# Adaptive-norm block with attention and 16 experts on one core: term stores on three DMA queues, row-maximum parts made on GpSimd, inverse sums one step earlier

## The chip, the cores and the metric

One core of one Trainium2 chip runs the whole program. The time is the device time of one execution in microseconds (us). Engines: PE is TensorE, DVE is VectorE, ACT is ScalarE, POOL is GpSimd, SP is SyncE, which here only issues DMAs; PEq, SPq and POOLq are the instruction queues of those engines.

## The reference

```
h = layernorm(x) * (1 + ca) + sa                       # x: 1024 x 256
q = (h Wq' + bq) / 4;  k = h Wk' + bk;  v = h Wv' + bv  # 16 heads of 16 columns
scores = q k' - slope[head] * |i - j|                  # 1024 x 1024 for each head
x = x + ga * (softmax(scores) v Wo' + bo)
h = layernorm(x) * (1 + cb) + sb
out = x + gb * sum over the top 4 of 16 experts of weight * (silu(h G) * (h U)) D
```

The modulations sa, ca, ga, sb, cb, gb come from a small product; ga and gb are kept at least 0.25 in size, with their sign.

## The kernel before, in words

The program has four stages: load and project; a loop over the heads; the output projection, second norm and routing; 47 expert tiles of 128 tokens each, and the weighted sum.

**Parts and terms.** Queries and keys are float32 and are split into three bfloat16 parts (`qk_part`: first, second, third). Scores are one bfloat16 matmul over stacked rows: six products of parts ("terms" 0 to 5, 16 rows each, `Q_PARTS`, `K_PARTS`), 24 rows for the distance bias, and two rows for the row maximum (`m_row`), which is subtracted inside the matmul. The first four terms need parts one and two alone, terms 4 and 5 need a third part. The stacked rows are put together by way of DRAM: SP stores the parts into `q_rows`, `k_rows` and `al_rows`, and loads a head's rows into `q_st`, `k_st` (`load_st`, `load_al`) and, for the maxima, into `qx`, `kx` (`load_max`, terms 0 to 3). Column half f=0 holds heads 0 to 7, half f=1 heads 8 to 15 (`HT` = 8). `store_head` stores terms 0 to 3 of heads 0 and 1, `store_terms(0)` terms 4 and 5 of those, `store_terms(1)` all six terms of heads 2 to 7 (12 DMAs of 192 KB), `store_terms(2)` all six of heads 8 to 15 (12 DMAs of 256 KB). These are issued at line 477, the loads of a head at 483 and 484 (maxima), 490, 492 and 498 (scores).

**The loop.** Every engine runs the same `step(c)` for c = -2 to 15, each in its own written order, with semaphores between them. In step c, PE computes the transposed scores of head c (line 1374, and 1378 for the bias of an own tile), the sum of probabilities times values (`sum_pv`, line 1392), and, one or two heads ahead, the plain scores whose row maximum DVE takes (line 1359, `row_max` at 1016). DVE also adds the own-tile bias (`own_tile`, 1027). ACT takes the exponentials (660), empties a head's result (`evac_o`, 673) and copies the transposed maxima of head c+1 out of PSUM as bfloat16 (`part_rows`, 680). DVE subtracts that copy from the maxima in PSUM (`rest_rows`, 1033) after its second pair of row maxima, and signals `m_done`. SP then places the two rows (`place_rows`, 532). The first `sum_pv` of a step writes the PSUM bank from which the maxima are read, and waits for `m_done` of head c+1. POOL stages the values (772), makes the bias tiles `bias_d` (765) and `bias_t` (759), and from c = 1 on loads one expert's weights in each step (842, 844), into the space of the early tiles, among them `qk_part`; before the first of these it waits for all stores. In step 0 SP issues `store_terms(2)` and waits for it before anything of step 1.

**The end of the loop.** The results of heads 0 to 13 go by way of DRAM (`store_o`, 525). In step 14 POOL's `join_heads` loads the sums and the results; DVE inverts the sums in step 15 (`invert_sums`, 1038); POOL stores the inverses and loads them spread over partitions; DVE multiplies (`normalise`, 1050). Heads 14 and 15 are merged on the chip (`merge_o` on PE at 1411, `normalise_last` on DVE at 1043). PE starts the output projection (`project_o`, 1417), turns the last two heads (1430), DVE copies (1058), and the projection goes on.

Of the kernel before, what the change touches and what calls it, by code (L numbers as in the profile page):

```python
# [17 lines left out]
P = 128  # L18
# [33 lines left out]
H_ACT = 3  # L52
N_PROJ = {(-2, 1): 2, (-2, 2): 2, (-2, 3): 2, (-1, 0): 2}
# [54 lines left out]
def adaln_block(nc, a, out):  # L108
    with ExitStack() as ctx:
# [91 lines left out]
        mx = sb("mx", [P, 2, NT])  # L201
        m_row = sb("m_row", [NT, R_M, P], BF16)
# [102 lines left out]
        qk_stored = [sem(f"qk_stored{n}") for n in range(3)]  # L305
        mx_in = [sem(f"mx_in{s}") for s in range(2)]
# [13 lines left out]
        m_part = sem("m_part")  # L320
# [117 lines left out]

        @block.sync
        def _(sp):  # L440
# [32 lines left out]
            def store_terms(n, f, first, last, terms):  # L473

                for w, (rows, parts) in enumerate(((q_rows, Q_PARTS), (k_rows, K_PARTS))):
                    for g in terms:
                        sp.dma_start(rows[first:last, D * g:D * g + D, :],  # L477
                                     qk_part[D * first - P * f:D * last - P * f, w, f, parts[g], :]).then_inc(qk_stored[n], 16)
# [30 lines left out]
            store_terms(0, 0, 0, 2, (4, 5))  # L509
# [63 lines left out]
        def _(act):  # L573
# [66 lines left out]
            for g in range(4):  # L640
                act.wait_ge(pe_group, V0 + g + 1)
                act.copy(v_all[:, 2 * g:2 * g + 2, :].rearrange("p t e -> p (t e)"), ps[:, bank_of[V0 + g], :]).then_inc(act_evac, 1)
            make_bias_t(1)
            call_table(ACT.Exp)
            for n in range(4, 8):
                evac_qk(n, Q1 + n - 4, (n - 4) // 2, 1, n % 2)
                if n > 4:
                    second_part(n - 1, (n - 5) // 2, 1, (n - 1) % 2)
            second_part(7, 1, 1, 1)
            def step(c):  # L650
# [899 lines left out]
```

## Time and profile before

| | us |
|---|---|
| median of 3 runs | 526.02 (525.6 to 528.59) |
| profiled execution | 523.35 |
| its span | 521.5 |
| PE busy in the span | 407.5 |
| DVE, ACT, POOL busy | 292.6, 239.6, 271.8 |

The profile shows one execution. Its own time is 1.85 us over its span and 2.67 us under the median. The views used are: the busy times; the chain of waits (what each instruction of the path that ended last was released by); the instructions of one engine in order of time; and the busy times, granted TensorE clock, DMA share and rate of chosen stretches.

### The profile page before, as it was taken

The page shows a single profiled execution, that of the slowest core. Times are in us where ns is not written, and L with a number is a line of the kernel's source. Part 1 is how long each engine was busy: PE and PEld are TensorE (multiplying, and loading weights), DVE is VectorE, ACT ScalarE, POOL GpSimd, SP SyncE. Part 2 cuts the span into 40 slices and gives each one's busy share as a digit, 9 for nine tenths or more (in the row PEclk, how much of TensorE's full clock was granted, in tenths as well). Part 3 has the DMA queues.
Part 4 walks back from the last instruction along what each step waited for, and adds up shares of the span by engine and source line. Part 5 has one row for each costly group of instructions (what it writes and reads, how often), then busy time and mean ns, then how long its engine had stood idle before and what let it go on. Part 6 is the DMA issues. An engine that isn't in the chain of part 4 may idle for free.

```text
span 521.5 us, 8465 instructions
## 1 busy us (share of the span) xinstructions
PE 407.5 (78%) x2558; PEld 219.4 (42%) x2560; DVE 292.6 (56%) x690; ACT 239.6 (46%) x502; POOL 271.8 (52%) x247
## 2 busy tenths in 40 slices
PE   3999219829888888888889867178999999999700
PEld 1774003313333333333333456135666666666400
DVE  3857615726777777778775136863343343434255
ACT  1367314616666666666667725103333333333211
POOL 5578953056666666666622400024676767776422
PEclk8699656968999999999999978559999999999955
DMA  7536432563544554555443552002222222233084
GB/s 230 221 66 208 166 121 77 193 197 102 147 147 147 145 147 146 149 146 142 139 137 118 129 127 81 1 14 67 85 84 88 72 75 81 80 87 66 0 266 136
DMA packets 37807, 63.00 MB, mean 121 GB/s; under 512 B 7281, under 2 KB 20007, under 8 KB 37774
## 3 DMA queue, kind: packets, MB, share of 16 engines
q1 hardware_dynamic: 27358, 38.22, 23.6%
q0 software_dynamic: 9872, 23.84, 16.5%
q10 hardware_dynamic: 544, 0.53, 0.3%
q8 instruction: 18, 0.29, 0.2%
q14 instruction: 15, 0.12, 0.1%
HBM read 46.44 MB, written 18.01 MB: 124 GB/s over the span
## 4 chain that ended last, share of the span: by engine, by line
PE 54%; DMA 12%; DVE 12%; SPq 9%; issue 7%; ACT 5%; POOL 0%; POOLq 0%; DVEq 0%
PE ps L1511 14%; PE ps L1374 9%; PE ps L1392 8%; PE ps L1521 8%; SPq L477 5%; DMA k_rows<-w_gu 4%; PE ps L1359 4%; ACT probs L660 4%; PE ps L1502 2%; PE ps L1378 2%; PE ps L1495 2%; DVE x_sb L1206 2%; DMA x_sb<-in_x 2%; DMA hT<-inv_rows 2%; DMA qx<-z_rows 1%
## 5 line engine op out<-in xcount | busy, mean ns | idle before, releaser
L1016 DVE CUSTOM_DVE_ANT_0 junk<-ps,bias_t 128x1024 bf16<-128x1024 f32 x128 | 155.3, 1219 | 55.1 <-PE ps L1359 55.0
L660 ACT ACTIVATE probs<-ps 128x512 f32<-128x512 f32 x256 | 140.7, 601 | 94.0 <-DVE ps L1027 63.2
L1374 PE MATMUL ps<-q_st,k_st 122*128 122x512 bf16 x256 | 84.8, 400 | 27.6 <-DMA q_st<-m_row 24.7
L1392 PE MATMUL ps<-probs,v_st 128*32 128x256 f32 x1024 | 70.8, 395 | 18.9 <-issue 18.2
L894 POOL DMA_INDIRECT probs<-xn_rows,bias_t x47 | 48.0, 1022 | 62.1 <-DVE bias_t L1177 48.1
L1511 PE MATMUL ps<-w_gu,probs 128*128 x188 | 80.4, 550 | 0.0
L759 POOL TENSOR_SCALAR bias_t<-dist,slopes 128x1920 f32<-128x1920 f32 x13 | 66.7, 5130 | 5.9 <-DVE mx L1016 5.5
L901 POOL DMA_INDIRECT z_rows<-probs,bias_t x47 | 48.0, 1021 | 37.0 <-DVE probs L1198 20.2
L1191 DVE TENSOR_TENSOR probs<-probs,ps 128x224 f32<-128x224 f32 x47 | 18.2, 387 | 79.9 <-ACT probs L727 79.9
L1374 PEld LDWEIGHTS ps<-q_st,k_st 122*128 122x128 bf16 x256 | 21.5, 99 | 85.8 <-issue 57.2
L772 POOL COPY v_st<-v_all 128x128 f32<-128x128 f32 x16 | 4.6, 290 | 85.4 <-PE ps L1392 85.2
L1521 PE MATMUL ps<-w_dn,probs 112*128 x188 | 48.4, 380 | 0.4 <-ACT probs L722 0.4
L1392 PEld LDWEIGHTS ps<-probs,v_st 128*32 128x32 f32 x1024 | 28.4, 111 | 47.9 <-issue 34.2
L1359 PE MATMUL ps<-kx,qx 64*128 64x512 bf16 x256 | 41.7, 399 | 6.3 <-DVE mx L1016 5.2
L716 ACT ACTIVATE probs<-ps,modc 128x128 f32<-128x128 f32 x47 | 21.5, 457 | 52.4 <-PE ps L1495 52.4
L1521 PEld LDWEIGHTS ps<-w_dn,probs 112*128 112x128 f32 x188 | 35.5, 189 | 20.2 <-issue 17.6
L1027 DVE TENSOR_TENSOR ps<-ps,bias_d 128x128 f32<-128x128 f32 x64 | 18.9, 295 | 39.4 <-PE ps L1374 39.4
L727 ACT ACTIVATE probs<-ps 128x224 f32<-128x224 f32 x47 | 16.8, 357 | 51.6 <-PE ps L1511 51.6
L1511 PEld LDWEIGHTS ps<-w_gu,probs 128*128 128x128 f32 x188 | 31.8, 189 | 18.6 <-issue 17.5
L1378 PEld LDWEIGHTS ps<-bias_d,ident 128*128 128x128 f32 x128 | 25.8, 202 | 4.4 <-issue 1.0
L1378 PE MATMUL ps<-bias_d,ident 128*128 128x128 f32 x128 | 25.5, 280 | 0.0
L1198 DVE TENSOR_TENSOR probs<-ps,gates 128x256 f32<-128x256 f32 x47 | 19.9, 424 | 6.4 <-PE ps L1521 3.8
(196 smaller groups left out, 481.7 us busy)
## 6 DMA issues: line engine op xcount, KB each, us to landing
k_st<-k_rows SPq DMA_DIRECT2D x32, 192.0 KB, 3.1
qx<-q_rows SPq DMA_DIRECT2D x32, 128.0 KB, 2.7
w_gu<-in_gate_proj POOLq DMA_DIRECT2D x16, 224.0 KB, 4.1
w_gu<-in_up_proj POOLq DMA_DIRECT2D x16, 224.0 KB, 4.4
w_dn<-in_down_proj POOLq DMA_DIRECT2D x16, 224.0 KB, 4.7
q_st<-q_rows SPq DMA_DIRECT2D x16, 192.0 KB, 2.6
kx<-k_rows SPq DMA_DIRECT2D x32, 64.0 KB, 2.5
os_rows<-o_sb SPq DMA_DIRECT2D x14, 128.0 KB
```

The costliest lines, as they stand in the source:

```text
L477: sp.dma_start(rows[first:last, D * g:D * g + D, :], qk_part[D * first - P * f:D * last - P * f, w, f, parts[g], :]).then_inc(qk_stored[n] ...
L660: act.activation(probs[:, j % 4, CH * ch:CH * ch + CH], ps_st[(NU * c + u) % 3], ACT.Exp).then_inc(exp_done, 1)
L759: pool.tensor_scalar(bias_t[:, h % 2, :], dist[:], slopes[:, h:h + 1], None, ALU.mult).then_inc(bias_p_done, 1)
L894: pool.indirect_dma_start(xg[:, n % 4, :], None, xn_rows, bass.IndirectOffsetOnAxis(ap=tab_i[:, n, 0:1].bitcast(U32), axis=0), bounds_chec ...
L901: pool.indirect_dma_start(z_rows, bass.IndirectOffsetOnAxis(ap=tab_i[:, n, 1:2].bitcast(U32), axis=0), y_sb[:, n % 4, :], None, bounds_che ...
L1016: dve.tensor_tensor_reduce(junk[:, n % 2, :], ps_max[n % 2].rearrange("p b n -> p (b n)"), bias_t[:, g % 2, off:off + T], 1.0, -3.0e38, AL ...
L1359: last = pe.matmul(ps_max[n % 2][:, r, :], qx[k, s, q * P:q * P + P], kx[k, s, :], start=True, stop=True)
L1374: last = pe.matmul(ps_st[n % 3], k_st[0:R_ALL, ch, s, j * P:j * P + P], q_st[0:R_ALL, s, CH * ch:CH * ch + CH], start=True, stop=not own)
L1378: last = pe.matmul(ps_st[n % 3][:, t * P:t * P + P], ident[:], bias_d[:, c % D_SLOTS, :], start=False, stop=True)
L1392: last = pe.matmul(ps_o[32 * g:32 * g + 32], v_st[:, c % 2, j, :], probs[:, j % 4, QG * g:QG * g + QG], start=(j == 0), stop=(j == NT - 1))
L1511: last = pe.matmul(ps[:, 2 + c % 2, 0:2 * INTER], xT[:, c % 2, kk, :], w_gu[:, bass.ds(e, 1), kk, :].rearrange("p x n -> p (x n)"), start= ...
L1521: last = pe.matmul(ps[:, 6 + c % 2, 0:E], hidT[0:IH, c % 2, kk, :], w_dn[0:IH, bass.ds(e2, 1), kk, :].rearrange("p x n -> p (x n)"), start ...
```

## The change

- `store_terms(1)` is split. Terms 0 to 3 of heads 2 to 7 (8 DMAs) are issued from ACT's queue, two after each of its four copies of the values; terms 4 and 5 (4 DMAs) stay on SP, after `load_max(2)` in step -1. `store_terms(2)` (12 DMAs) goes to POOL's queue, four in each of steps 0, 1 and 2. SP waits for them before it loads what they hold.
- SP's order: `load_al(0)` now stands before `load_st(1)`; `store_o(13)` ahead of `load_st(15)` in step 14.
- ACT copies the maxima as float32 (`m_f`, signal `m_copied`); POOL makes both bfloat16 parts from the copy (`split_rows`); DVE's `rest_rows` is gone. `sum_pv` waits for `m_copied`.
- POOL's gate work (eight instructions, lines 827 to 837) moves from before the loop into steps 3 to 6. The expert loads begin in step 7: one a step to step 12, three a step in steps 13 to 15, and the last behind the loop; in each step they stand after `bias_t`, and in step 14 after `join_heads`.
- `invert_sums` moves from step 15 to the end of step 14, `normalise` into the end of step 15, `merge_o(14)` and `normalise_last(14)` one pair earlier, and `merge_o(15)` behind the first three projections.

```diff
+        def store_term(eng, w, f, first, last, g):
+            rows, part = ((q_rows, Q_PARTS[g]), (k_rows, K_PARTS[g]))[w]
+            return eng.dma_start(rows[first:last, D * g:D * g + D, :],
+                                 qk_part[D * first - P * f:D * last - P * f, w, f, part, :])
...                                                    # sync
-            store_terms(0, 0, 0, 2, (4, 5))
+            store_terms(0, 0, 2, (4, 5))
...
             load_st(0)
-            load_st(1)
-            store_terms(1, 0, 2, HT, range(6))
             sp.wait_ge(al_stored, 16)
             load_al(0)
+            load_st(1)
             load_al(1)
-            sp.wait_ge(qk_stored[1], 16 * 12)
...
             def step(c):
+                if c == H - 2:
+                    store_o(c - 1)
                 if 2 <= c + 1 < H:
+                    if c == 1:
+                        sp.wait_ge(qk_stored[1], 16 * 4)
+                    if c + 1 == HT:
+                        sp.wait_ge(qk_stored[2], 16 * 12)
                     sp.wait_ge(st_ready, NU * c)
                     load_st(c + 1)
                     load_al(c + 1)
-                if 0 <= c - 1 < H_LOOP:
+                if 0 <= c - 1 < H_LOOP - 1:
                     store_o(c - 1)
                 if 0 <= c + 1 < H:
                     place_rows(c + 1)
                 if 2 <= c + 3 < H:
+                    if c == -1:
+                        sp.wait_ge(qk_terms, 16 * 8)
+                    if c + 3 == HT:
+                        sp.wait_ge(qk_stored[2], 16 * 12)
                     sp.wait_ge(max_used, NT * c + 2 * NT)
                     load_max(c + 3)
-                if c == 0:
-                    sp.wait_ge(qk_split, 8)
-                    store_terms(2, 1, HT, H, range(6))
-                    sp.wait_ge(qk_stored[2], 16 * 12)
+                if c == -1:
+                    sp.wait_ge(qk_split, 4)
+                    store_terms(1, 2, HT, (4, 5))
...                                                    # scalar
             for g in range(4):
                 act.wait_ge(pe_group, V0 + g + 1)
                 act.copy(v_all[:, 2 * g:2 * g + 2, :].rearrange("p t e -> p (t e)"), ps[:, bank_of[V0 + g], :]).then_inc(act_evac, 1)
+                act.wait_ge(qk_second, 4)
+                for w in range(2):
+                    store_term(act, w, 0, 2, HT, g).then_inc(qk_terms, 16)
...
             def part_rows(g):
                 act.wait_ge(mT_ready, g + 1)
                 if g >= 1:
-                    act.wait_ge(m_in, 16 * R_M * g)
-                act.copy(m_row[:, 0, :], ps_m).then_inc(m_part, 1)
+                    act.wait_ge(m_done, g)
+                act.copy(m_f[:], ps_m).then_inc(m_copied, 1)
+            part_rows(0)
+            second_part(6, 1, 1, 0)
...                                                    # gpsimd
+            def split_rows(g):
+                pool.wait_ge(m_copied, g + 1)
+                if g >= 1:
+                    pool.wait_ge(m_in, 16 * R_M * g)
+                link(pool.tensor_copy(m_row[:, 0, :], m_f[:]))
+                pool.tensor_tensor(m_row[:, 1, :], m_f[:], m_row[:, 0, :], ALU.subtract).then_inc(m_done, 1)
+            split_rows(0)
             third_part(7, 1, 1, 1)
...                                                    # gpsimd, step(c), after stage_v and make_bias_d
+                if 1 <= c + 1 < H:
+                    split_rows(c + 1)
+                if 0 <= c and c + 3 < H:
+                    make_bias_p(c + 3)
+                if 0 <= c < 3:
+                    pool.wait_ge(qk_split, 8)
+                    for w in range(2):
+                        for g in (2 * c, 2 * c + 1):
+                            store_term(pool, w, 1, HT, H, g).then_inc(qk_stored[2], 16)
+                if c == 3:
+                    gate_signs()
...
-                if c >= 1:
-                    load_expert(c - 1)
-                if 0 <= c and c + 3 < H:
-                    make_bias_p(c + 3)
                 if c == H - 2:
                     join_heads()
+                for n in range(first_expert(c), first_expert(c + 1)):
+                    load_expert(n)
+
+            def first_expert(c):
+                return max(0, min(c, H - 3) - C_EXP) + max(0, c - H + 3) * 3
...                                                    # vector, step(c), pair p
-                    if p == 1 and 0 <= c + 1 < H:
-                        rest_rows(c + 1)
-                    if c == H - 1 and p == 1:
+                    if c == H - 2 and p == 3:
                         invert_sums()
+                    if c == H - 1 and p == 2:
+                        normalise_last(H - 2)
                     if c == H - 1 and p == 3:
-                        normalise_last(H - 2)
+                        dve.wait_ge(att_in, 16 * 4)
+                        normalise(slice(0, P), 0)
+                        normalise(slice(0, P - 2 * D), 1)
...                                                    # tensor
-                    if c == H - 1 and p == 2:
+                    if c == H - 1 and p == 1:
                         merge_o(H - 2)
...
-                    pe.wait_ge(m_done, min(H, c + 2))
+                    pe.wait_ge(m_copied, min(H, c + 2))
...
-            merge_o(H - 1)
             pe.wait_ge(wo_done, 1)
             pe.wait_ge(att_done, 1)
             for t in range(3):
                 project_o(t, 0)
+            merge_o(H - 1)
```

## Rows read from the trace of the kernel before

**Rows 1.** The chain of waits, 30 to 125 us: start, length, what.

```profile
43.03 5.57 DMA k_rows<-w_gu
54.70 2.01 SPq L477
65.57 6.89 DMA k_rows<-w_gu
98.95 7.22 DMA k_rows<-w_gu
```

**Rows 2.** SP's queue in order of time: start, length, line, issue, count.

```profile
43.72 0.39 SPq L512 DMA_DIRECT2D al_rows<-w_gu  x1
72.48 1.41 SPq L532 DMA_DIRECT2D q_st<-m_row  x2
107.50 1.57 SPq L498 DMA_DIRECT2D k_st<-al_rows  x2
```

**Rows 3.** Stretches: start:end, length, busy of each engine, granted clock, DMA share, GB/s.

```profile
56.00:72.00 16.00, 2.22 (x8) 0.44 (x8) 5.17 (x10) 1.30 (x2) 15.21 (x11) 0.53 0.39 146
88.00:104.00 16.00, 14.53 (x135) 6.18 (x131) 12.03 (x25) 10.31 (x21) 0.87 (x2) 1.00 0.52 188
143.80:157.10 13.30, 11.83 (x107) 5.04 (x106) 10.49 (x22) 9.06 (x19) 8.11 (x6) 1.00 0.49 144
300.00:308.00 8.00, 3.94 (x25) 2.79 (x26) 2.77 (x4) 2.02 (x4) 0.51 (x1) 0.68 0.91 203
```

**Rows 4.** PE in order of time; in brackets the idle time before, and its releaser.

```profile
75.02 1.44 PE L1374 MATMUL ps<-q_st,k_st 122*128 122x512 bf16 x3 [14.34 <-DMA q_st<-m_row]
115.88 1.44 PE L1374 MATMUL ps<-q_st,k_st 122*128 122x512 bf16 x3 [10.39 <-DMA q_st<-m_row]
131.26 0.82 PE L1374 MATMUL ps<-q_st,k_st 122*128 122x512 bf16 x3
268.30 0.39 PE L1378 MATMUL ps<-bias_d,ident 128*128 128x128 f32 x2
270.06 1.07 PE L1392 MATMUL ps<-probs,v_st 128*32 128x256 f32 x16 [1.37 <-issue]
```

**Rows 5.** DVE and ACT before that matmul of 270.06 us.

```profile
267.86 0.24 ACT L680 CAST m_row<-ps 8x128 bf16<-8x128 f32 x1
269.68 0.27 DVE L1033 TENSOR_TENSOR m_row<-ps,m_row 8x128 bf16<-8x128 f32 x1
271.82 1.23 DVE L1016 CUSTOM_DVE_ANT_0 junk<-ps,bias_t 128x1024 bf16<-128x1024 f32 x1 [1.86 <-PE ps L1359]
```

**Rows 6.** The costliest groups of the page: busy, mean ns, idle before and its releaser.

```profile
L1392 PE MATMUL ps<-probs,v_st 128*32 128x256 f32 x1024 | 70.8, 395 | 18.9 <-issue 18.2
```

**Rows 7.** ACT in order of time: results emptied in steps 2, 3; last value copy.

```profile
119.68 0.37 ACT L673 COPY o_sb<-ps 128x256 f32<-128x256 f32 x1 [1.69 <-PE ps L1392]
133.60 0.38 ACT L673 COPY o_sb<-ps 128x256 f32<-128x256 f32 x1
41.43 0.58 ACT L642 COPY v_all<-ps 128x512 f32<-128x512 f32 x1 [1.14 <-PE ps L1274]
```

**Rows 8.** POOL's groups by line: busy us, mean ns.

```profile
L759 POOL TENSOR_SCALAR bias_t<-dist,slopes 128x1920 f32<-128x1920 f32 x13 | 66.7, 5130 | 5.9 <-DVE mx L1016 5.5
L842 POOL DMA_DIRECT2D w_gu<-in_gate_proj x16 | 12.3, 771 | 11.9 <-DMA k_rows<-w_gu 11.9
L772 POOL COPY v_st<-v_all 128x128 f32<-128x128 f32 x16 | 4.6, 290 | 85.4 <-PE ps L1392 85.2 <-POOL v_all L811 0.2
L837 POOL TENSOR_TENSOR x_sb<-x_sb,o_bias 128x2048 f32<-128x2048 f32 x1 | 4.5, 4492 | 0.1
```

**Rows 9.** The chain of waits around the end of the loop.

```profile
291.74 0.86 DVE sum_c L1038
295.68 8.72 DMA hT<-inv_rows
```

**Rows 10.** DVE in order of time at the end of step 14.

```profile
288.88 0.30 DVE L1027 TENSOR_TENSOR ps<-ps,bias_d 128x128 f32<-128x128 f32 x1 [2.18 <-PE ps L1374]
```

More of the change, by code:

```diff
@@ L52 @@
 H_ACT = 3
+C_EXP = 7
 N_PROJ = {(-2, 1): 2, (-2, 2): 2, (-2, 3): 2, (-1, 0): 2}
@@ L201, in adaln_block @@
         mx = sb("mx", [P, 2, NT])
+        m_f = sb("m_f", [NT, P])
         m_row = sb("m_row", [NT, R_M, P], BF16)
@@ L305, in adaln_block @@
         qk_stored = [sem(f"qk_stored{n}") for n in range(3)]
+        qk_terms = sem("qk_terms")
         mx_in = [sem(f"mx_in{s}") for s in range(2)]
@@ L319, in adaln_block @@
         mT_ready = sem("mT_ready")
-        m_part = sem("m_part")
+        m_copied = sem("m_copied")
         m_done = sem("m_done")
@@ L471, in store_head, with store_terms @@
                                  src).then_inc(qk_head[h], 16)
-            def store_terms(n, f, first, last, terms):
-                for w, (rows, parts) in enumerate(((q_rows, Q_PARTS), (k_rows, K_PARTS))):
+            def store_terms(n, first, last, terms):
+                for w in range(2):
                     for g in terms:
-                        sp.dma_start(rows[first:last, D * g:D * g + D, :],
-                                     qk_part[D * first - P * f:D * last - P * f, w, f, parts[g], :]).then_inc(qk_stored[n], 16)
+                        store_term(sp, w, 0, first, last, g).then_inc(qk_stored[n], 16)
             def load_max(g):
@@ L646, in _, with part_rows @@
                 evac_qk(n, Q1 + n - 4, (n - 4) // 2, 1, n % 2)
-                if n > 4:
+                if 4 < n < 7:
                     second_part(n - 1, (n - 5) // 2, 1, (n - 1) % 2)
+            def part_rows(g):
+                act.wait_ge(mT_ready, g + 1)
+                if g >= 1:
[3 more added lines that the diff above has]
+            second_part(6, 1, 1, 0)
             second_part(7, 1, 1, 1)
@@ L663, in step @@
                         evac_o(c - 1)
-                    if u == 3 and 0 <= c + 1 < H:
+                    if u == 3 and 1 <= c + 1 < H:
                         part_rows(c + 1)
@@ L866, in step @@
                     make_bias_d(c + 3)
-                if c == 1:
+                if 1 <= c + 1 < H:
[4 more added lines that the diff above has]
+                    pool.wait_ge(qk_split, 8)
+                    for w in range(2):
+                        for g in (2 * c, 2 * c + 1):
+                            store_term(pool, w, 1, HT, H, g).then_inc(qk_stored[2], 16)
+                if c == 3:
+                    gate_signs()
+                if c == 4:
+                    gate_sizes()
+                if c == 5:
+                    gate_output()
+                if c == 6:
+                    add_o_bias()
+                if c == C_EXP:
                     for h in range(2):
@@ L871, in step @@
                     for n in range(3):
-                        pool.wait_ge(qk_stored[n], 16 * (4, 12, 12)[n])
+                        pool.wait_ge(qk_stored[n], 16 * (4, 4, 12)[n])
+                    pool.wait_ge(qk_terms, 16 * 8)
                     pool.wait_ge(al_stored, 16)
@@ L1028, in own_tile @@
                                   ALU.add).then_inc(own_done, 1)
-            def rest_rows(g):
-                dve.wait_ge(m_part, g + 1)
-                dve.tensor_tensor(m_row[:, 1, :], ps_m, m_row[:, 0, :], ALU.subtract).then_inc(m_done, 1)
             def invert_sums():
@@ L1052, in _ @@
             steps(step)
-            dve.wait_ge(att_in, 16 * 4)
-            normalise(slice(0, P), 0)
-            normalise(slice(0, P - 2 * D), 1)
             normalise_last(H - 1)
```

30 lines of the change are left out of this document (16 added, 14 removed).

## The prediction

> **What bounds the kernel now.** I read the chain of waits first. Outside the expert tiles it leaves the engines at three places. The first is ahead of head 0. SP waits 5.57 us for the term stores of heads 0 and 1, then spends 1 to 2 us on each of twelve more issues and 6.89 us on their landing [rows 1], so the maximum rows of head 0 are placed only at 72.48 [rows 2], and PE, which has nothing else, stands idle for 14.34 us [rows 4]. The second is ahead of head 2: the twelve stores of the upper half, issued from 85.8 us on, end in a wait of 7.22 us [rows 1], and PE idles 10.39 us [rows 4]. The third is the join at the end of the loop, a DMA of 8.72 us before the output projection [rows 9].
>
> The stretches say what the steady loop is. A step takes 13.30 us, of which PE is busy 11.83, DVE 10.49, ACT 9.06 and POOL 8.11, at a granted clock of 1.00 [rows 3]: PE is nearest to being the bound, yet 1.47 us are missing. PE in order of time has them in one place, 1.37 us before the first sum of probabilities times values [rows 4], with "issue" as releaser, so the profile names nobody. The code names `m_done` there. DVE's subtraction ends at 269.95 and the matmul starts at 270.06 [rows 4, 5]: it is the subtraction, queued behind a row maximum, that releases PE. The group of that line has 18.2 us of such idle time [rows 6], 14 waits: 0.58 in step 0, 1.37 in step 1, 1.10 in step 2 and eleven times 1.37 in steps 3 to 13.
>
> **The loop's wait.** With `m_copied` in its place, PE is released by ACT's copy, which ends at 267.86 + 0.24 = 268.10, 1.96 us ahead of the matmul [rows 4, 5]. PE is free at 268.30 + 0.39 = 268.69 [rows 4], so the wait is gone whole. What is late next? The following plain scores need DVE. It was idle 1.86 us before the next row maximum at 271.82 [rows 5]; with all of PE 1.37 earlier it would start at 270.45, and it is free at 269.68, as its subtraction is gone. So DVE follows, and a step becomes 13.30 - 1.37 = 11.93, with PE at 99%. The gain lies between 0.6 us a step (if DVE's 10.49 and waits for exponentials leave twice the present slack) and 1.37; I take 1.37, since every engine behind that point waits for PE. Thirteen steps give 17.8 us (steps 1 to 13; step 0's 0.58 I leave out, its pace is set by loads).
>
> POOL gets two instructions of 8x128 in each step. None of that kind is in the trace; the nearest is the copy at 0.29 [rows 8]; below it I take nothing, above it the 0.6 of the 128x128 bias tile. At 0.29 its step is 0.29 + 0.60 + 0.58 + 5.13 = 6.6 us, with three expert issues at 0.77, 0.73, 0.68 it is 8.8 [rows 8], both under 11.93. The rows are ready about 0.8 us after ACT's copy, at 268.9, which is before DVE's 269.95, so `place_rows` is not later. The four term stores in steps 0 to 2 (some 0.77 each, 3.1 us) and the gate work in steps 3 to 6 (at most 0.7 + 4.49 = 5.2 us, step 6 [rows 8]) make 9.7 and 11.8 us. Step 6 is nearly full, and may run a little into step 7, where the values staged are wanted a step later: nothing. If that cover failed, it would be 5.2 us once.
>
> **Ahead of head 2.** SP no longer stores or waits in step 0; head 2's rows are loaded as in any other step, some 3 us before use. The 10.39 us of idle time go. After it the granted clock is 0.50 until about 121 us, so step 2 is slower: results are emptied at 119.68 and 133.60, 13.92 apart instead of 13.30, and the first of these comes 3.80 after the step's first matmul at 115.88 against 2.34 in step 3, whose first is at 131.26 [rows 4, 7]: 0.6 + 1.5 = 2.1 us. Together 12.5 us. The bounds are 8 (if the stores from POOL's queue delay the loads of head 2 by half a landing) and 13.
>
> **Ahead of head 0.** Twelve issues from 52.4 on and the landing behind them, to 65.57 + 6.89 = 72.46 [rows 1], go from in front of `place_rows(0)`. What replaces them? The chain becomes: term stores of heads 0 and 1 (43.03 + 5.57 = 48.6 [rows 1]), `al_rows` stored (issued 43.72 [rows 2], 9.1 us to landing, 52.8), two `load_al` at 1.57 [rows 2] and one `load_st` at 1.25, so 4.4 us, rows placed in 1.41 [rows 2], 1.1 more to PE's start. Unhindered, SP would place at 57.2 and head 0 start at 59.7. POOL's split rows then come last: ACT's copy at 57.5 (below) and some 2 us of POOL's queue make 59.5, and head 0 starts at 59.5 + 1.4 + 1.1 = 62.0: a gain of 13.0 us at most against 75.02 [rows 4]. But eight of the stores now run from ACT's queue between 36.8 and 52. While SP's stores ran, 146 GB/s moved with a DMA share of only 0.39, and 188 GB/s at 0.52 in the second batch [rows 3]: a few engines work at their rate while the rest stand idle, and a store of 192 KB takes 1.3 us however it is queued. Eight take 10.5 us on those engines. The small stores of heads 0 and 1 and `al_rows` need these too. Wholly in front, they push 52.8 to 63.3 and head 0 to 70.2, a gain of 4.8. About 3 us of the ten are done by 43.0, when SP's begin; the other 7.3 come in front: 60.1, and head 0 at 67.0. I take 8.0 us.
>
> The Trainium skill ("DMA: Bandwidth & Descriptors", "Issuing engines are not separate DMA queues") says that DMAs of all issuing engines share the same 16 DMA engines, and that another issuer saves issue time alone. By that rule this term would be the lower one, 4.8; the share of 0.39 in the trace agrees that the issuer is not what limits these stores.
>
> The price on ACT: its last value copy ends at 42.0 [rows 7]. Eight issues at 0.7, half of it in the 1.14 us gaps, put it 2.3 us later; at the 2.01 of a blocked issue [rows 1] it is 7 us. The projections of the upper half then come to ACT that much later; head 0's copied maxima move from 55.1 to 57.5 or 62. SP wants them at 64.5, so the first costs nothing. Moving the gate work away frees POOL from 56.5 to 71; nothing there waits for it, so nothing is gained either.
>
> **The end.** `invert_sums` can start behind DVE's last own tile of step 14, at 289.2 [rows 10] instead of 291.74 [rows 9]: 2.5 us earlier. The landing of the inverses has 8.72 us [rows 9] with experts behind it; there are more now, so I keep it: 301.9. `normalise` then lets PE go 2.5 us sooner. `merge_o(15)` moves behind three projections and its 0.7 us and DVE's 0.5 no longer hide: the turning starts as early as before plus about 0.7. I take 1.8 us; bounds are -1 (landing at 203 GB/s [rows 3] shared with seven experts, 4.7 MB) and 6 (inverses in before the loop ends). `store_o(13)` ahead of `load_st(15)` moves that load from 277.2 to 280.9; it lands by 287, head 15 wants it at 289.9: nothing. Seven experts at 203 GB/s take 23 us, from 294.5 to 318; PE wants them at about 350: nothing.
>
> **The sum.** 17.8 + 12.5 + 8.0 + 1.8 = 40.1. From the profiled execution, 523.35, it gives 483.3; from the median, which is 2.67 higher, 485.9. I forecast 484.5.
>
> **Rivals.**
> - *The loop gives half* (0.15). The wait is replaced by one for an exponential or a row maximum. At 0.6 a step the loop gives 7.8, and the time is 494.5. For it: DVE would be at 10.22 of 11.93, 86% of a step, and every exponential of an own tile waits for it. Against it: its idle 1.86 us just behind the wait [rows 5].
> - *The front gives nothing* (0.17). ACT is blocked at issue (2.01 each), head 0's maxima come at 62 or later and the stores contend: gain 0 instead of 8 gives 492.5.
> - *The front gives all* (0.12). The stores on ACT end before SP's begin to matter: 13.0 instead of 8.0 gives 479.5.
> - *Slower than before* (0.02). POOL becomes the bound through the new split, place: between `bias_d` and `bias_t` in each step. To undo the gains of 22.3 us elsewhere, fourteen steps must be 1.6 us longer than 13.30, 14.9 us; POOL's 6.0 without the split leaves 8.9 us for two tiny instructions. At 9.7 us for the pair the step is 15.7 and the time 537. It decides from 4.5 us an instruction; rows of 0.29 speak against it [rows 8].
> - *No change* (0.01): gains in the loop given back in full by a later stage.
>
> **The numbers.** The forecast has 0.53. The range of 474 to 497 holds the rivals of both neighbouring kinds; below lie the upper bounds of all terms together (50 us), above them two rivals at once. A difference under 1% could not be told from none. Faster by over 1%: 0.97; within: 0.01; slower: 0.02.
>
> **What would show it.** PE's idle time at line 1374 behind `q_st<-m_row`: no second entry, and a first of 5 to 8 us. No "issue" time at the `sum_pv` line and a step of 11.9 to 12.0 us. ACT's value copies 2 us apart and more. `sum_c` inverted under 290 on the old scale, 2.5 us before. It would be wrong if a step stays over 12.5, if SP's queue waits long for `qk_terms`, or if PE waits for experts before the first tile.

## The result, and the profile after

The changed kernel takes 486.63 us (median of ten runs, 481.73 to 492.69) where the kernel before, in runs beside it, takes 527.48 (524.00 to 529.49): a ratio of 0.918, with a 95% interval of 0.9141 to 0.922. (Every ratio here leaves out executions more than 1.5% above the fastest of their kernel; the medians and ranges keep them.) The forecast was 484.5, the range 474 to 497, and faster. One term of its sum had the wrong sign, though, and a gain that it did not name stood in for it.

The changed kernel was run once more beside the experiments (`after_again`: 487.3, 483.94 to 491.73, ratio 0.9266, 0.9194 to 0.9337). Its profiled execution took 483.94 us, that of the first set 489.14; the one of 483.94 is compared with the 523.35 of before, since both lie low in their ranges.

PE's waits, `after_again`: line, releaser, us in total, times, longest.

```profile
PE ps L1529 <- DVE probs L1221: 6.9, 1, 6.9
PE ps L1430 <- DMA q_st<-m_row: 6.1, 1, 6.1
...
PE ps L1473 <- DVE attT L1109: 2.9, 1, 2.9
PE ps L1415 <- DMA kx<-k_rows: 2.9, 3, 1.9
```

One wait for `q_st<-m_row` is left of two: ahead of head 2 nothing is waited for. PE in order of time, and the groups of engines by line (busy, mean ns, idle before), the same kernel:

```profile
68.23 1.44 PE L1430 MATMUL ps<-q_st,k_st 122*128 122x512 bf16 x3 [6.06 <-DMA q_st<-m_row]
71.27 1.03 PE L1415 MATMUL ps<-kx,qx 64*128 64x512 bf16 x4 [0.75 <-DMA kx<-k_rows]
...
145.93 1.07 PE L1448 MATMUL ps<-probs,v_st 128*32 128x256 f32 x16
...
L1448 PE MATMUL ps<-probs,v_st 128*32 128x256 f32 x1024 | 68.8, 386 | 0.7 <-ACT probs L689 0.7
L850 POOL CAST m_row<-m_f 8x128 bf16<-8x128 f32 x16 | 4.5, 279 | 21.7 <-ACT m_f L673 21.7
L851 POOL TENSOR_TENSOR m_row<-m_f,m_row 8x128 bf16<-8x128 f32 x16 | 6.7, 419 | 1.4
```

Head 0 starts at 68.23 instead of 75.02 [rows 4]. The sum of probabilities times values, with 18.2 us of "issue" ahead of it before [rows 6], has no such time left (its 0.7 us are a wait for an exponential), and the matmul of 145.93 starts with no wait at all. POOL pays 0.28 and 0.42 us for the new pair.

The stretches: start:end, length, busy of PE, its weight loads, DVE, ACT and POOL, granted clock, DMA share, GB/s.

```profile
68.00:76.00 8.00, 7.02 (x35) 2.98 (x37) 4.00 (x8) 3.92 (x9) 2.95 (x3) 0.57 0.41 117
76.00:88.00 12.00, 11.90 (x109) 4.96 (x105) 10.30 (x20) 9.00 (x19) 8.18 (x10) 1.00 0.70 173
144.00:155.86 11.86, 11.76 (x108) 4.96 (x107) 10.30 (x21) 8.95 (x20) 10.85 (x7) 1.00 0.35 98
280.00:290.00 10.00, 8.21 (x40) 8.10 (x38) 4.31 (x32) 3.04 (x4) 0.00 (x0) 0.50 0.16 56
```

A step takes 11.86 us and PE is busy for 11.76 of it, 99%; POOL's 10.85 in this one include gate work, and over 190 to 201.86 us it is at 8.81. The stretch of 76 to 88 has the full clock of 2.4 GHz; before, the first 13 us after head 0's start were at the half one:

```profile
75.00:88.00 13.00, 11.45 (x56) 4.08 (x56) 6.86 (x14) 6.17 (x12) 5.12 (x1) 0.51 0.26 66
```

Cut at events that both traces have, the ledger of the two profiled executions is:

| stretch | before | after_again | gain | forecast |
|---|---|---|---|---|
| start to head 0's first matmul | 75.02 | 68.23 | 6.8 | 8.0 |
| to ACT's emptying of head 0's result | 19.43 | 16.20 | 3.2 | 0 |
| to that of head 15's | 206.9 | 175.8 | 31.1 | 30.3 |
| to the first gather of the expert tiles | 47.27 | 48.54 | -1.3 | 1.8 |
| to the end of the span | 172.9 | 173.3 | -0.4 | 0 |
| span | 521.5 | 482.1 | 39.4 | 40.1 |

### The profile page after: what moved, and what is told of

It is laid out like the page before. It is cut to its first block, busy times and chain, and to the rows that moved or that the text cites. A ratio compares the mean times of both kernels' runs of the same rounds, so it can differ in the third digit from the quotient of the medians.

```text
span 487.3 us, 8500 instructions
## 1 busy us (share of the span) xinstructions
PE 405.9 (83%) x2558; PEld 220.9 (45%) x2560; DVE 289.9 (59%) x674; ACT 238.1 (49%) x502; POOL 290.1 (60%) x291
## 4 chain that ended last, share of the span: by engine, by line
PE 59%; DMA 13%; DVE 11%; SPq 6%; ACT 4%; issue 4%; POOL 0%; POOLq 0%; DVEq 0%
PE ps L1567 15%; PE ps L1430 10%; PE ps L1577 8%; PE ps L1448 8%; PE ps L1415 5%; ACT probs L689 3%; PE ps L1558 3%; DMA al_rows<-w_gu 3%; PE ps L1434 2%; PE ps L1551 2%; DVE x_sb L1262 2%; DMA x_sb<-in_x 2%; DMA kx<-k_rows 2%; DMA hT<-inv_rows 2%; SPq L506 2%
## 5 line engine op out<-in xcount | busy, mean ns | idle before, releaser
L689 ACT ACTIVATE probs<-ps 128x512 f32<-128x512 f32 x256 | 139.1, 601 | 53.3 <-DVE ps L1091 42.4
L1430 PE MATMUL ps<-q_st,k_st 122*128 122x512 bf16 x256 | 83.2, 392 | 9.7 <-DMA q_st<-m_row 6.9
L1567 PE MATMUL ps<-w_gu,probs 128*128 x188 | 81.4, 556 | 0.0
L963 POOL DMA_INDIRECT z_rows<-probs,bias_t x47 | 48.1, 1024 | 37.5 <-DVE probs L1254 19.2
L1448 PE MATMUL ps<-probs,v_st 128*32 128x256 f32 x1024 | 69.4, 389 | 0.7 <-ACT probs L689 0.7
L1247 DVE TENSOR_TENSOR probs<-probs,ps 128x224 f32<-128x224 f32 x47 | 18.2, 388 | 81.0 <-ACT probs L749 81.0
L1415 PE MATMUL ps<-kx,qx 64*128 64x512 bf16 x256 | 40.7, 390 | 9.8 <-DMA kx<-k_rows 5.1
L1448 PEld LDWEIGHTS ps<-probs,v_st 128*32 128x32 f32 x1024 | 26.9, 110 | 27.5 <-issue 12.2
L1415 PEld LDWEIGHTS ps<-kx,qx 64*128 64x128 bf16 x256 | 11.0, 93 | 30.5 <-DVE mx L1080 10.1
```

What stands on the lines that cost most here:

```text
L689: act.activation(probs[:, j % 4, CH * ch:CH * ch + CH], ps_st[(NU * c + u) % 3], ACT.Exp).then_inc(exp_done, 1)
L963: pool.indirect_dma_start(z_rows, bass.IndirectOffsetOnAxis(ap=tab_i[:, n, 1:2].bitcast(U32), axis=0), y_sb[:, n % 4, :], None, bounds_che ...
L1415: last = pe.matmul(ps_max[n % 2][:, r, :], qx[k, s, q * P:q * P + P], kx[k, s, :], start=True, stop=True)
L1430: last = pe.matmul(ps_st[n % 3], k_st[0:R_ALL, ch, s, j * P:j * P + P], q_st[0:R_ALL, s, CH * ch:CH * ch + CH], start=True, stop=not own)
L1448: last = pe.matmul(ps_o[32 * g:32 * g + 32], v_st[:, c % 2, j, :], probs[:, j % 4, QG * g:QG * g + QG], start=(j == 0), stop=(j == NT - 1))
L1567: last = pe.matmul(ps[:, 2 + c % 2, 0:2 * INTER], xT[:, c % 2, kk, :], w_gu[:, bass.ds(e, 1), kk, :].rearrange("p x n -> p (x n)"), start= ...
```

## The experiments

Each kernel is the changed one with the edit shown. Those of one group ran on one chip and share their runs of the kernel before, whose medians were 528.36 (with `after_again`, `loop_back`, `split_dve`, `spread`), 529.65 (with `split_thirds` to `end_back`) and 527.47 us (the rest).

### The changed kernel again

> The changed kernel once more, unchanged, since the profiled execution was one of its longer ones (489.14 us against 481.7 to 488.6 for others). If the 2.65 us that the stretch from the last head's result to the first gather is longer than before belong to that execution, a shorter one shows the stretch at 47.3 us or under; if they belong to the change (seven experts still landing), it stays at 49.9. Time 482 to 488.

The stretch from the last result to the first gather took 48.54 us, between the two values expected. The eight profiles of kernels with the changed order at the end have it at 48.54 to 51.73, 50.3 in the mean; the kernel before and the five that undo this order, in whole or in part, have 46.25 to 49.78, 47.5 in the mean. So the loss belongs to the change and not to one execution. That landing experts cause it is not shown.

### The loop's part undone

```diff
-                    act.wait_ge(m_done, g)
-                act.copy(m_f[:], ps_m).then_inc(m_copied, 1)
+                    act.wait_ge(m_in, 16 * R_M * g)
+                act.copy(m_row[:, 0, :], ps_m).then_inc(m_copied, 1)
...                                                    # vector, behind pair 1
+                dve.wait_ge(m_copied, g + 1)
+                dve.tensor_tensor(m_row[:, 1, :], ps_m, m_row[:, 0, :], ALU.subtract).then_inc(m_done, 1)
...                                                    # tensor
-                    pe.wait_ge(m_copied, min(H, c + 2))
+                    pe.wait_ge(m_done, min(H, c + 2))
```

> The changed kernel with the maxima's parts made as before: ACT writes the first as bfloat16, DVE subtracts from PSUM, the sums of probabilities times values wait for that. Theory A (the wait set the step): steps of 13.3 us and 1.37 us of idle time before the first sum of each step again, 13 x 1.4 = 18 us more, 502 us. Rival B (the stores' absence from SP set most of the gain): under 8 us more, 492.

Measured: 510.83 us (509.21 to 513.26), ratio 0.9695 (0.963 to 0.976), 24 us above the changed kernel. PE's waits in it:

```profile
PE ps L1452 <- issue: 19.2, 14, 1.7
...
PE ps L1419 <- DMA kx<-k_rows: 6.2, 4, 2.4
```

Fourteen waits are back, 19.2 us in all, and a step is 13.30 again. Its profiled execution is 25.9 us longer than that of `after_again`: 13 times 1.44, or 18.7, in the steps, 3.6 in steps 2 and 3, where PE waits for loads, 1.1 up to head 0's result, and 2.7 between the last result and the gather. The loop's term is shown, 1.44 a step; theory A's 502 us lacked the rest.

### Both parts made by DVE, off PE's path

```diff
-                if 1 <= c + 1 < H:                    # gpsimd
-                    split_rows(c + 1)
...                                                    # vector, behind pair 1
+                link(dve.tensor_copy(m_row[:, 0, :], m_f[:]))
+                dve.tensor_tensor(m_row[:, 1, :], m_f[:], m_row[:, 0, :], ALU.subtract).then_inc(m_done, 1)
```

PE goes on waiting for `m_copied` alone. The question was whether taking the work from DVE gains anything, or only that PE no longer waits for it.

> Both parts made by DVE from ACT's float32 copy, where DVE's subtraction stood before; POOL makes none; TensorE waits for the copy as in the changed kernel. Theory A (it is the release by the copy that counts): no difference to the changed kernel, 484 within 1.5 us, steps of 11.9 us, as DVE has 1 us idle in each. Rival B (it is DVE's relief that counts): the two instructions of 0.27 us and their link lengthen each step by 0.5 us, 7 us in all, 491.

Measured: 527.58 us (525.23 to 531.21), ratio 1.0006. Neither theory had this: two instructions of 8x128 cost as much as the whole change gains. DVE, then POOL, in order of time in this kernel:

```profile
184.82 2.85 DVE L1098 CAST m_row<-m_f 8x128 bf16<-8x128 f32 x1
187.70 0.28 DVE L1099 TENSOR_TENSOR m_row<-m_f,m_row 8x128 bf16<-8x128 f32 x1
...
182.48 5.12 POOL L781 TENSOR_SCALAR bias_t<-dist,slopes 128x1920 f32<-128x1920 f32 x1
```

DVE's copy lasts 2.85 us and ends at 187.67; POOL's bias tile ends at 187.60. So it is with all thirteen copies that start beside a bias tile: each ends 0.07 or 0.08 us after it. The sixteen copies have 0.21 us as their shortest time and 2.80 as their median, and PE waits 32.5 us for row maxima in this kernel. It looks as if the copy can't go on until POOL's instruction ends. The next kernel tests that.

### The same, with POOL's bias tile in three instructions

```diff
-                pool.tensor_scalar(bias_t[:, h % 2, :], dist[:], slopes[:, h:h + 1], None, ALU.mult).then_inc(bias_p_done, 1)
+                w = W_DIST // 3
+                for n in range(3):
+                    last = pool.tensor_scalar(bias_t[:, h % 2, w * n:w * n + w], dist[:, w * n:w * n + w], slopes[:, h:h + 1],
+                                              None, ALU.mult)
+                last.then_inc(bias_p_done, 1)
```

> split_dve once more, with POOL's 5.1 us bias instruction cut into three of 1.7 us. Its DVE copy of 8x128 took 2.8 us beside the long one and ended when that ended, against 0.21 us elsewhere. Theory A (DVE's copy waits until POOL's running instruction ends): the copies take 1.7 us at most, mean near 1, and the time falls by 10 to 25 us from split_dve's 527.6. Rival B (the copy from SBUF is slow for its own form or its semaphore): 2.8 us again, 527 again.

Measured: 496.36 us (495.25 to 502.29), ratio 0.9413 (0.9327 to 0.9499): 31 us less, for the same work in shorter pieces, and more than the 10 to 25 expected. DVE, then POOL, in order of time:

```profile
166.65 0.34 DVE L1102 CAST m_row<-m_f 8x128 bf16<-8x128 f32 x1
167.03 0.28 DVE L1103 TENSOR_TENSOR m_row<-m_f,m_row 8x128 bf16<-8x128 f32 x1
...
166.13 1.89 POOL L783 TENSOR_SCALAR bias_t<-dist,slopes 128x640 f32<-128x640 f32 x1
```

The copy lasts 0.34 us, and the longest of the sixteen 1.17. So POOL's long instruction made the copy long, and not the copy's own form: that is shown. When it is let go is not: of twelve copies that start beside a piece, three end 0.08 or 0.09 us behind its recorded end, but nine, like this one (166.99, in a piece of 166.13 to 168.02), end with some 1.0 us of a piece still to run.

The question of the last section is answered here, too: in seven of the thirteen steps from the first result on, a step is 11.86 with DVE making both parts. It is the earlier release of PE that gives the step, and not the relief of DVE. In three others, of 13.36, the subtraction behind the copy lasts 0.78 to 0.80 us instead of 0.28. The rest of the 9 us above the changed kernel is not settled: PE waits 7.8 us for row maxima and 9.9 for loads, against 4.1 and 2.9 in `after_again`.

The Trainium skill says this of the two engines ("SBUF — State Buffer", section "Who interferes with whom"): a `copy` or `cast` of VectorE can enter a mode in which it takes the port pair that it shares with GpSimd, and "whoever issues first gets the shared pair for the whole instruction; the other fully blocks". By that rule a copy ends with the POOL instruction that it met. The trace of `split_dve` agrees, 2.85 us beside a running bias tile and 0.21 at the shortest; that of `split_thirds` agrees in three of twelve copies, and there the measurement decides.

The memory read matters. The subtraction of the kernel before read its maxima from PSUM. Twelve of its sixteen ran beside a bias tile, and none took more than 0.28 us:

```profile
256.38 0.28 DVE L1033 TENSOR_TENSOR m_row<-ps,m_row 8x128 bf16<-8x128 f32 x1
...
256.16 5.13 POOL L759 TENSOR_SCALAR bias_t<-dist,slopes 128x1920 f32<-128x1920 f32 x1
```

The same subtraction with both inputs in SBUF took 0.62 to 1.27 us in the four steps of `split_dve` in which POOL's gate work ran beside it, and 0.28 in the twelve others.

### POOL's twelve stores over five steps

```diff
-                if 0 <= c < 3:
+                if 0 <= c < 5:
                     pool.wait_ge(qk_split, 8)
-                    for w in range(2):
-                        for g in (2 * c, 2 * c + 1):
-                            store_term(pool, w, 1, HT, H, g).then_inc(qk_stored[2], 16)
+                    for n in range((0, 2, 4, 7, 10)[c], (2, 4, 7, 10, 12)[c]):
+                        store_term(pool, n % 2, 1, HT, H, n // 2).then_inc(qk_stored[2], 16)
```

> The twelve stores of heads 8 to 15 from POOL's queue in five steps (2, 2, 3, 3, 2) instead of three (4 each). Theory A (four stores in a row fill the DMA engines that SP's loads of the next heads need, which costs TensorE 0.2, 0.4 and 2.6 us in steps 2 and 3): these waits go, 3 us less than the changed kernel. Rival B (the loads wait for something else, such as SP's own order): the same waits at the same places, no difference.

Measured: 485.44 us (483.43 to 486.77), ratio 0.9211 (0.9157 to 0.9265): no difference from the changed kernel can be told by the time. The traces differ, though. SP's queue in the first profile of the changed kernel and its stretch of 94 to 112 us, then PE's wait:

```profile
95.81 4.65 SPq L506 DMA_DIRECT2D k_st<-al_rows  x2
107.58 4.24 SPq L506 DMA_DIRECT2D k_st<-al_rows  x2
...
94.00:112.00 18.00, 14.89 (x133) 6.32 (x131) 13.15 (x27) 12.17 (x25) 10.90 (x13) 1.00 0.78 175
...
112.09 0.60 PE L1415 MATMUL ps<-kx,qx 64*128 64x512 bf16 x4 [2.56 <-DMA kx<-k_rows]
```

The same in `spread`:

```profile
95.60 1.58 SPq L506 DMA_DIRECT2D k_st<-al_rows  x2
107.16 3.42 SPq L506 DMA_DIRECT2D k_st<-al_rows  x2
...
94.00:112.00 18.00, 17.80 (x160) 7.52 (x162) 15.52 (x32) 13.32 (x29) 11.09 (x13) 1.00 0.60 156
```

At a DMA share of 0.78, SP's two issues take 4.65 us instead of 1.57 [rows 2], the loads for the maxima queued behind them land late, and that execution lost 3.1 us over steps 2 and 3. In `spread` the share is 0.60 and the thirteen steps behind the first result last 11.86 each. In `after_again` the share is 0.79 as well and 0.2 us are lost, so the collision costs between next to nothing and some us from one execution to the next. The profiles together show a pattern: with four stores a step 3.1, 0.2, 3.6 (`loop_back`), 6.3 (`act_back`) and 5.3 us (`end_back`) are lost in these steps, and nothing in any of the five with the stores spread. (`split_dve` and `split_thirds`, whose steps are uneven throughout, are left out.) That speaks for theory A; only the medians, 485.44 and 487.3, are too close to show it.

### ACT's eight stores back on SP's queue

```diff
-                act.wait_ge(qk_second, 4)
-                for w in range(2):
-                    store_term(act, w, 0, 2, HT, g).then_inc(qk_terms, 16)
...                                                    # sync, behind load_st(0), load_st(1), ahead of load_al(0)
+            for w in range(2):
+                for g in range(4):
+                    store_term(sp, w, 0, 2, HT, g).then_inc(qk_terms, 16)
```

> The changed kernel with terms 0 to 3 of heads 2 to 7 issued by SP again, behind load_st(1), terms 4 and 5 staying late. Theory A (these stores run on a few DMA engines at 146 GB/s from whatever queue; what helped head 0 is that SP no longer waits for their landing and has four fewer): ACT's queue itself gives 2 us or less, head 0 starts at 67 to 70, time within 2 us of the changed kernel. Rival B (the second issuer gives the gain of the front): head 0 starts at 74 or later, 6 us more.

(`load_st(1)` stands ahead of `load_al(0)` again.) Measured: 491.01 us (489.77 to 493.6), ratio 0.9272 (0.921 to 0.9334), which can't be told from `after_again`'s 0.9266. PE and SP in order of time in it:

```profile
70.72 1.44 PE L1430 MATMUL ps<-q_st,k_st 122*128 122x512 bf16 x3 [10.41 <-DMA q_st<-m_row]
102.60 1.04 PE L1415 MATMUL ps<-kx,qx 64*128 64x512 bf16 x4 [5.30 <-DMA kx<-k_rows]
...
52.80 4.88 SPq L445 DMA_DIRECT2D q_rows<-w_gu  x4
57.73 4.84 SPq L445 DMA_DIRECT2D k_rows<-w_gu  x4
```

SP spends 9.7 us on the eight issues, and head 0 starts 2.5 us later than in `after_again`, a little past theory A's 67 to 70 and far from rival B's 74. So the issuer is worth 2.5 of the 6.8 us there, and less behind it: head 0's result comes at 85.36 instead of 84.43, only 0.9 later. The other 4.3 come with what this kernel keeps of the change: four of the twelve stores are issued later, and the landing of all is no longer waited for ahead of `place_rows(0)`. Which of the two gives how much was not run.

### POOL's twelve stores back on SP in step 0, with their wait

```diff
-                if 0 <= c < 3:                        # gpsimd, the stores of the upper half
...                                                    # sync
+                if c == 0:
+                    sp.wait_ge(qk_split, 8)
+                    for w in range(2):
+                        for g in range(6):
+                            store_term(sp, w, 1, HT, H, g).then_inc(qk_stored[2], 16)
+                    sp.wait_ge(qk_stored[2], 16 * 12)
```

> The changed kernel with the twelve stores of heads 8 to 15 on SP in step 0 again, waited for there. Theory A (the forecast): TensorE idle some 10 us ahead of head 2, clock at half behind it, the small waits of steps 2 and 3 gone: 9 to 10 us more, 494. Rival B (the front, now shorter, hides part of the stores): under 5 us more.

Measured: 501.7 us (499.65 to 502.7), ratio 0.9472 (0.9408 to 0.9537). PE:

```profile
107.63 1.44 PE L1431 MATMUL ps<-q_st,k_st 122*128 122x512 bf16 x3 [12.47 <-DMA q_st<-m_row]
```

The wait ahead of head 2 is back, 12.47 us, and head 0's result to head 1's takes 25.85 us instead of 11.86: 14.0 us. The forecast's 12.5 for this term is shown, and some 1.5 more. The kernel's 501.7 us are 14.4 above `after_again`, which ran on another chip, and past both values expected (494, and under 5 more).

### The end as it was

```diff
-                    if c == H - 2 and p == 3:
+                    if c == H - 1 and p == 1:
                         invert_sums()
...                                                    # tensor
-            merge_o(H - 1)                            # behind three projections
+            merge_o(H - 1)                            # ahead of them
```

(`normalise` and `merge_o(14)` stand where they stood, too.)

> The changed kernel with DVE's and TensorE's order at the end as before (inverse sums in step 15, normalising behind the loop, merging ahead of the projections), all else as changed. Theory A (the forecast): 1.8 us more. Rival B (the trace of the changed kernel: the inverses are stored 5.3 us after their issue instead of 1.9, as the loads of the results are ahead of them in POOL's queue, so that the earlier start is lost): no difference beyond 1 us.

Measured: 488.22 us (483.21 to 491.61); no difference from the changed kernel can be told, as rival B had it. Its last result to the first gather takes 46.25 us, against 48.54. The chain in `after_again` (start, length, what):

```profile
246.16 0.96 DVE sum_c L1097
247.41 4.99 DMA inv_rows<-sum_c
...
253.29 8.40 DMA hT<-inv_rows
261.72 1.24 DVE attT L1109
...
281.57 6.66 PE ps L1512 x32
```

and in `end_back`:

```profile
255.00 0.86 DVE sum_c L1093
256.15 1.89 DMA inv_rows<-sum_c
258.94 8.13 DMA hT<-inv_rows
267.09 1.24 DVE attT L1105
```

The inversion starts 14.1 us ahead of the last result (260.23) instead of 9.6 (264.62). Its store takes 4.99 us instead of 1.89, so normalising starts 1.5 behind the last result instead of 2.5: of 4.5 us earlier, 1.0 arrives. Then the 32 router matmuls take it back: 6.66 us. In `end_back` they take 3.93, by PE in order of time:

```profile
285.58 3.93 PE L1511 MATMUL ps<-rwT,hT 128*128 128x16 f32 x32
```

The granted clock is 0.50 over 280 to 290 us in `after_again`. All eight profiles with the new order had this group at the half clock (370 ns each). Of the six others, one had, `spread_end_al`; the other five, that of before among them (264 ns), had 0.94 or more. (In the last two of the next section the inversion is early and the rest of the order old.)

### Two edits together, and three steps beyond

`spread_end` joins `spread` and `end_back`. The others build on it: `spread_end_al` stores `al_rows` right behind `load_max(0)`, `spread_end_al_join` also inverts in step 14 and lets SP load `attT`, and `spread_end_al_join_warm` runs six matmuls, whose results are not used, ahead of the router's transposes.

```diff
                 load_max(h)                            # spread_end_al
+                if h == 0:
+                    sp.wait_ge(al_done, 1)
+                    sp.wait_ge(sign_done, 1)
+                    sp.dma_start(al_rows.rearrange("g r n -> r g n"), al_part[:]).then_inc(al_stored, 16)
...                                                    # spread_end_al_join, sync, step 14
+                    sp.dma_start(attT[:, 0, :], os_rows[0:half, 0:D, :]).then_inc(att_rows, 16)
+                    sp.dma_start(attT[0:D * (H_LOOP - half), 1, :], os_rows[half:H_LOOP, 0:D, :]).then_inc(att_rows, 16)
...                                                    # spread_end_al_join_warm, tensor
+            keep_warm(6, 4)
```

> The changed kernel with both findings: upper stores spread over five steps, and DVE's and TensorE's order at the end as before. Theory A (four stores in a row held up SP's loads by 3 to 6 us in the traces of the changed kernel, and the new order at the end costs 2.3 us between the last head's result and the first gather, 48.5 against 46.3, as the router's matmuls run at half the clock): 4 to 6 us under the changed kernel, about 480, that stretch 46.3. Rival B (both differences are chance of single executions): no difference.

> spread_end with al_rows stored between load_max(0) and load_max(1) instead of behind the small term stores. Theory A (head 0 waits for al_rows, which is stored from 48 us on and lands at 60): al_rows lands some 6 us earlier, then load_st(0), which waits for the small term stores, sets the time, and head 0 starts at 65 to 66 instead of 68.2: 2 to 3 us less. Rival B (the engines that carry the stores are full whatever the order): head 0 at 68 again.

> spread_end_al with the results' two loads issued by SP in step 14 instead of ahead of the inverses in POOL's queue, and the sums inverted in step 14 again. Theory A (the inverses' store waits behind these loads): it takes 2 us again instead of 5.3, the spread inverses land before the last head is done, TensorE's wait of 2.8 us for the normalising shrinks under 1, 2 to 3 us less. Rival B (the loads and the inverses share the DMA engines in any queue): 1 us or less.

> spread_end_al_join with six junk matmuls of 512 columns ahead of the transposes of the normalised tokens, where TensorE is idle 2.8 us; their results are not used. Theory A (idle time there lowers the granted clock of the transposes and router matmuls): they run at the full clock, 1 to 3 us less. Rival B (the clock of that stretch does not hang on this idle time): no difference, or up to 1 us more where the junk delays the transposes.

| kernel | median (range), us | ratio | head 0 | last result to gather |
|---|---|---|---|---|
| spread_end | 484.29 (481.49 to 488.05) | 0.9211 (0.9155 to 0.9267) | 68.09 | 48.00 |
| spread_end_al | 489.23 (487.25 to 490.64) | 0.9289 (0.9245 to 0.9333) | 70.63 | 49.78 |
| spread_end_al_join | 487.72 (484.18 to 490.01) | 0.9258 (0.921 to 0.9307) | 73.24 | 46.29 |
| spread_end_al_join_warm | 485.77 (483.05 to 487.49) | 0.9218 (0.9174 to 0.9263) | 71.81 | 47.55 |

None beats the changed kernel beyond its interval, and no theory A of the four came out whole. `spread_end` lost nothing in steps 2 and 3, but its last stretch is 48.00 and not 46.3, with the router's matmuls at the full clock. `spread_end_al_join_warm` changed little where it aimed: the 32 router matmuls took 3.96 us without its six and 3.64 with them, and the whole stretch is 1.3 longer, not shorter. Storing `al_rows` early was meant to take its 12.98 us from the front; the chain of `spread_end_al` shows who pays:

```profile
40.35 2.08 SPq L491
42.47 2.32 SPq L492
44.83 2.67 SPq L491
47.54 1.76 SPq L492
49.34 1.96 SPq L445
52.95 8.77 DMA k_rows<-w_gu
```

The store of 1,536 KB is now ahead of the small ones. SP's issues behind it take 1.8 to 2.7 us each and the term stores of heads 0 and 1 land at 61.7, so head 0 starts 2.5 us later than in `spread_end`. In `spread_end_al_join` the store of the inverses takes 5.28 us although POOL issues no `attT` load ahead of it: it is not that load's place in the queue that slows the store. What does was not tried.

## Why the prediction was right, and where not

**The loop: as forecast.** 13 times 1.37 was forecast and a step of 11.93. It is 11.86, and undoing this part alone brings 1.44 a step back. PE is the bound at 99%, DVE has 10.30 of 11.86, not the 10.22 forecast. The rival that the loop gives half is out.

**Ahead of head 2: as forecast.** 12.5 forecast, 14.0 by `pool_back`. The stores that replace SP's sit on POOL's queue, and delay the loads of two steps later in some executions, which was the lower bound's reason (8). In the first profile of the changed kernel that cost 3.1 us, in the second 0.2, in three of its variants 3.6 to 6.3, and nothing where the stores were spread.

**Ahead of head 0: 6.8 instead of 8.0.** The mechanism stood: the small stores and `al_rows` queue behind ACT's. The size did not. The chain of `after_again` in order of time:

```profile
40.48 1.67 SPq L492
42.20 1.72 SPq L491
43.96 1.24 SPq L492
...
47.95 12.98 DMA al_rows<-w_gu
60.95 0.82 SPq L506
```

SP reaches `al_rows` at 47.95 instead of 43.72 [rows 2], because its loads for the maxima, 0.60 us each before, take up to 1.72 beside ACT's stores. The store then needs 12.98 us, not 9.1. Both are ACT's stores' doing: in `act_back`, where SP issues them later, each of these loads takes 0.60 again and `al_rows` lands 9.06 us after its issue. In `after_again` it lands at 60.9, where I had 60.1; the two `load_al` and one of the `load_st` follow, and head 0 starts at 68.23 instead of 67.0. The term measured 6.8 and `act_back` gives the issuer 2.5 of it. By the rule of the Trainium skill that the prediction cites ("DMA: Bandwidth & Descriptors", "Issuing engines are not separate DMA queues") I had 4.8 here, which is 2.0 too low. The price on ACT was between my two values of 2.3 and 7, and hidden, as said:

```profile
42.84 2.05 ACTq L445 DMA_DIRECT2D k_rows<-w_gu  x1
44.93 0.59 ACT L657 COPY v_all<-ps 128x512 f32<-128x512 f32 x1 [3.57 <-issue]
```

The last value copy ends at 45.5 instead of 42.0 [rows 7], 3.5 us later, and what follows on ACT is 5.4 us later; head 0's maxima are copied at 57.3, close to the earlier of the two times forecast, and POOL has split the rows at 61.4, four us before SP asks. The rivals in which the front gives nothing or all, with head 0 at 75.0 or 62.0, are out.

**Step 0: 3.2 us that I did not forecast.** From head 0's start to its result 16.20 us instead of 19.43. I had put 2.1 us on the half clock behind the wait ahead of head 2, but took the same effect at head 0 (75 to 88 us in the trace of before) as given. It is shorter now. In the first 8 us after head 0's start PE is busy for 7.25 us instead of 6.47, and the full clock is granted from 76 on, 8 us after the start instead of 13. The idle time ahead of head 0 does not set it: `act_back` has 10.41 us of it, more than `after_again`'s 6.06, and the shortest step 0 of all, 14.65. What does was not tried. The gain itself is sure: all thirteen profiles of kernels with the change have 14.65 to 17.47.

**The end: the step that failed.** I forecast a gain of 1.8 and it cost 1.3 in `after_again`, the best of the eight profiles with this order, and 2.8 by the two means above. The inversion did start early, and more than said. Two steps of the chain ate it. I kept the landing of the inverses at 8.72 and did not look at the store ahead of it, `inv_rows`, which went from 1.9 to 5.0. And I priced the move of `merge_o(15)` by the 0.7 us of its own matmuls, not by the clock of what comes later. Against before: the router starts 0.9 us earlier behind the last result, its matmuls take 6.85 instead of 3.77, and DVE's next stage, partly beside them, gives 0.9 back: 0.9 - 3.1 + 0.9 = -1.3. That the new order is what costs the clock is not shown, as one kernel with the old order had it too, and `spread_end` has 48.00 at the full clock.

**POOL: mis-sized, without effect.** The pair costs 0.28 and 0.42 instead of 0.29 each, 1.9 us more over 16. The rival in which POOL becomes the bound is out; what `split_dve` shows to be costly is a DVE copy from SBUF beside POOL, and this change has POOL make the copy. No step of the prediction saw that this choice mattered.

**The sum.** 6.8 + 3.2 + 31.1 - 1.3 - 0.4 = 39.4 against 40.1. It is near since 3.2 unforeseen and 0.8 in the loop make good for 1.2, 3.1 and 0.4. That the sum is as close as this is in part luck.

## What to carry to other kernels

An "issue" releaser before a group that recurs in each step is worth a look in the code. If the wait named there is for more than the reader needs (here the subtraction, where PE only needed the copy), waiting for the earlier event gives the idle time back in full as long as the next engine has slack. When small work is moved between VectorE and GpSimd, ask first from which memory it reads and what long instruction runs on the other. Stores on another engine's queue can still delay the loads, and in some executions only: look at more than one profile, and spread them. And a tail should be read to its end: an early start only counts after each of its links, and the clock of the matmuls behind it, are priced.

## What was not expected of the hardware

- A DVE copy of 8x128 from SBUF took 2.80 us in the median beside 5.12 us instructions of POOL, and 0.21 at the shortest; PE then waited 32.5 us for DVE in a kernel of 527 us. A subtraction of the same size that read PSUM took 0.27 or 0.28 beside the same instructions.
- An issue on SP took 0.6 us with a quiet queue, 1.7 beside ACT's stores, and 2.67 at the most behind a store of 1,536 KB. ACT's own issues reached 2.05 and held up its compute for 3.57 us, against 1.14 between the same copies before.
- The same 32 router matmuls took 3.77 us at before's clock, and 6.85 where the whole stretch was granted 0.50.
